# Rotary and sliding-window attention of two layers, rewritten from the rotated q and k to the context

## The diff under test

The sine and cosine parts are no longer added on VectorE: TensorE transposes both into the same PSUM bank and accumulates. k is multiplied by its inverse norm before the tables; q's inverse norm becomes the per-partition scale of the instruction that masks the scores and takes their minimum (q's tables carry a minus sign). The scores of two pairs of heads are made together in both banks, as 64x64 tiles of TensorE, in token order; one mask of two 128x128 tiles is read by VectorE. The exponentials work in place in SBUF. One copy brings out each transposed tile of q and k, and one copy on VectorE brings out the context of two pairs. The order of the steps on each engine is drawn anew (left out here, as are the tables of constants).

```diff
-NR = [2 * QUAD, 3]
+NR = [2 * QUAD, 4]
 NPT = [2 * QUAD, 4]
...
-    tables = np.stack([np.stack([cos * scale * QK_SCALE, cos / scale], 1),
-                       np.stack([sin * scale * QK_SCALE, sin / scale], 1)], 1).astype(np.float32)
+    tables = np.stack([np.stack([cos * scale * -QK_SCALE, cos / scale], 1),
+                       np.stack([sin * scale * -QK_SCALE, sin / scale], 1)], 1).astype(np.float32)
...
-        qz = each("qz", [P, HL // 2, NW, 2, WINDOW])
-        kT = each("kT", [P, HL // 2, NW, WINDOW])
+        qkT = each("qkT", [P, 2, HL // 2, T])
...
                         pool.wait_ge(S["l_raw"][s], l * NU + n + 1)
+                        pool.wait_ge(S["l_rawk"][s], l * NU + n + 1)
...
-                for i in range(NC, len(JOBS)):
-                    s, a, h = JOBS[i]
-                    if i == NC:
-                        pe.wait_ge(L["masks"], 16)
-                    if h % (HL // 2) == 0:
-
-                        need("l_qkT", s, ((a - 1) * NU + (2 * NT if h else NT)) * N_QKT)
-                    if i < NC + NSB:
-                        pe.wait_ge(maxed, NC)
-                    else:
-                        pe.wait_ge(exped, exps_done(i - NSB + 1))
-                    o = ps_s[:, i % NSB, :]
-                    mm(o, identb, mask_local, start=True, stop=False)
-                    for w in range(NW):
-
-                        q, k = qz[s][:, h // 2, w].rearrange("p j q -> p (j q)"), kT[s][:, h // 2]
-                        if w == 0:
-                            mm(o[:, 0:WINDOW], q, k[:, BLOCK_AT[0], :], start=False, stop=False)
-                            continue
-                        lo, hi = sorted((BLOCK_AT[w - 1], BLOCK_AT[w]))
-                        last = mm(o[:, w * P:(w + 1) * P], q, k[:, lo:hi + 1:hi - lo, :], start=False, stop=w == NW - 1)
+                for c in range(NH):
+                    s, l, g = half_of(c)
+                    need("l_qkT", s, l * NU + (g + 1) * NT)
+                    pe.wait_ge(maxed, NC + 2 * c)
+                    for p in range(2):
+                        for t in range(NT):
+                            cols = slice(p * T + t * P, p * T + (t + 1) * P)
+                            for j in range(2):
+                                rows = slice(j * DH, (j + 1) * DH)
+                                for w in range(2):
+                                    to = slice(w * WINDOW, (w + 1) * WINDOW)
+                                    q = qkT[s][rows, 0, 2 * g + p, t * P + w * WINDOW:t * P + (w + 1) * WINDOW]
+                                    key = t * (1 + w) * WINDOW
+                                    last = mm(ps_s[to, j, cols], q, qkT[s][rows, 1, 2 * g + p, key:key + P], start=True, stop=True)
                     last.then_inc(scored, 1)
                     yield
...
-                    pe.wait_ge(kept, i + 1)
-                    if h == 0:
-                        need("l_v_mid", s, 32 * a)
-                    pe.wait_ge(ctx_kept, NQ + i - NC)
-                    if i > NC:
-                        pe.wait_ge(ctx_kept2, i - NC)
-                    pt, of = probT[1][:, i % NPT[1]], slice(h // 2 * P, (h // 2 + 1) * P)
-                    for w in range(NW):
-                        cols = slice(w * P, (w + 1) * P)
-                        last = mm(ps_v[:, cols], vl[s][:, VTILE[w], of], pt[:, cols], start=True, stop=True)
+                for c in range(NH):
+                    s, l, g = half_of(c)
+                    pe.wait_ge(kept, NC + 2 * (c + 1))
+                    if g == 0:
+                        need("l_v_mid", s, 32 * (l + 1))
+                    if c:
+                        pe.wait_ge(ctx_kept2, c)
+                    else:
+                        pe.wait_ge(ctx_kept, NQ)
+                    for p in range(2):
+                        pt, lo = probT[1][:, (NC + 2 * c + p) % NPT[1], :], p * T
+                        for tile, cols, of in ((0, slice(0, P), 0), (NT, slice(P, P + WINDOW), 2 * P),
+                                               (1, slice(P + WINDOW, T), 2 * P + WINDOW)):
+                            for j in range(2):
+                                v = (4 * g + 2 * p + j) * DH
+                                at_q = of + j * P
+                                last = mm(ps_v[j * DH:(j + 1) * DH, lo + cols.start:lo + cols.stop], vl[s][:, tile, v:v + DH],
+                                          pt[:, at_q:at_q + cols.stop - cols.start], start=True, stop=True)
                     last.then_inc(summed, 1)
                     yield
...
+                        need("l_qkT", s, k - 1)
+                    need("l_cos", s, 2 * k + 2)
+                    need("l_sin", s, k + 1)
                     for j in range(HL // 2):
-                        last = nc.tensor.transpose(DB[n % 2][s][:, j * P:(j + 1) * P], rot1[s][:, n, j * P:(j + 1) * P], ident)
+                        cols = slice(j * P, (j + 1) * P)
+                        mm(DB[n % 2][s][:, cols], rot1[s][:, n, cols], ident, start=j == 0, stop=False, is_transpose=True)
+                        last = mm(DB[n % 2][s][:, cols], rot2[s][:, n, cols], ident, start=False, stop=j == HL // 2 - 1,
+                                  is_transpose=True)
                     last.then_inc(S["l_qkT_ps"][s], 1)
...
-                    slot = i % NR[1]
-                    if i >= NC + NR[1]:
-                        act.wait_ge(turned, i - NR[1] + 1)
+                    p, slot = prob[1][:, i % NR[1], :], i % NR[1]
                     act.wait_ge(maxed, i + 1)
-                    for w in range(NW):
-                        cols = slice(w * P, (w + 1) * P)
-                        A(prob[1][:, slot, cols], ps_s[:, i % NSB, cols], ACT.Exp, bias=nmx[1][:, slot, w:w + 1],
-                          accum_out=sums[1][:, slot, w:w + 1]).then_inc(exped, 1)
+                    for b in range(NW):
+                        cols = slice(b * P, (b + 1) * P)
+                        A(p[:, cols], p[:, cols], ACT.Exp, scale=-1.0, bias=nmx[1][:, slot, b:b + 1],
+                          accum_out=sums[1][:, slot, b:b + 1]).then_inc(exped, 1)
                     yield
...
-                for i in range(NC, len(JOBS)):
-                    s, a, h = JOBS[i]
-                    act.wait_ge(summed, sums_done(i + 1))
-                    A(*ctx_half(s, h // 2, 0), ACT.Copy).then_inc(ctx_kept, 1)
-                    yield
...
+                    A(squares[s][:, n % 2, :], DB[QB[n]][s], ACT.Square).then_inc(S["l_sq"][s], 1)
                     A(raw[s][:, n, :], DB[QB[n]][s], ACT.Copy).then_inc(S["l_raw"][s], 1)
-                    A(squares[s][:, n % 2, :], DB[QB[n]][s], ACT.Square).then_inc(S["l_sq"][s], 1)
...
-                    t = n % NT
-                    pairs = slice(n // NT * (HL // 4), (n // NT + 1) * (HL // 4))
-                    A(kT[s][:, pairs, t::NT, :], DB[n % 2][s][:, T:].rearrange("p (a w k) -> p a w k", w=NT, k=WINDOW), ACT.Copy
-                      ).then_inc(S["l_qkT"][s], 1)
-                    yield
-                    for j in range(2):
-                        half = slice(j * DH, (j + 1) * DH)
-                        A(qz[s][half, pairs, t * NT:(t + 1) * NT, j, :],
-                          DB[n % 2][s][half, 0:T].rearrange("p (a w q) -> p a w q", w=NT, q=WINDOW), ACT.Copy
-                          ).then_inc(S["l_qkT"][s], 1)
+                    g, t = n // NT, n % NT
+                    A(qkT[s][:, :, 2 * g:2 * g + 2, t * P:(t + 1) * P],
+                      DB[n % 2][s].rearrange("p (a h t) -> p a h t", a=2, t=P), ACT.Copy).then_inc(S["l_qkT"][s], 1)
                     yield
...
-                    dve.wait_ge(scored, NQ + i - NC + 1)
-                    V_.tensor_reduce(nmx[1][:, i % NR[1], :], ps_s[:, i % NSB, :].rearrange("p (w k) -> p w k", w=NW),
-                                     AX_X, ALU.max, negate=True).then_inc(maxed, 1)
+                    slot, c, p = i % NR[1], (i - NC) // 2, (i - NC) % 2
+                    s, l, g = half_of(c)
+                    dve.wait_ge(scored, NQ + c + 1)
+                    need("l_newton", s, 3 * (2 * l + g + 1))
+                    if i >= NC + NR[1]:
+                        dve.wait_ge(turned, i - NR[1] + 1)
+                    for t in range(NT):
+                        for j in range(2):
+                            b, h = 2 * t + j, 2 * p + j
+                            last = V_.tensor_tensor_reduce(
+                                out=prob[1][:, slot, b * P:(b + 1) * P], in0=ps_s[:, j, p * T + t * P:p * T + (t + 1) * P],
+                                in1=mask_local[:, t * P:(t + 1) * P], scale=rn[s][:, 2 * g + t, h:h + 1], scalar=3.4e38,
+                                op0=ALU.add, op1=ALU.min, accum_out=nmx[1][:, slot, b:b + 1])
+                    last.then_inc(maxed, 1)
                     yield
...
             def ctx_keeps():
-                for i in range(NC, len(JOBS)):
-                    s, a, h = JOBS[i]
```

(97 more changed lines are left out.)

4 lines of the change are left out of this document (1 added, 3 removed).

## The program it belongs to

```python
def _layer(x, wqkv, qs, ksc, wo, lg, lb, w1, b1, w2, b2):   # x: (batch, 256, 128), twice (DEPTH = 2)
    h = shift_token(x)
    q, k, v = jnp.split(h @ wqkv, 3, axis=-1)               # 8 heads of 64
    q, k, v = (to_heads(q), to_heads(k), to_heads(v))
    q = l2norm(q) * qs
    k = l2norm(k) * ksc
    q, k = rotary_xpos(q, k)        # q * cos * scale + rotate_half(q) * sin * scale, k with 1 / scale
    # token i sees the tokens i - 64 to i; softmax of 8 * (q . k)
    o = local_attention(q, k, v)
    o = o.transpose(0, 2, 1, 3).reshape(b, n, INNER)
    x = x + o @ wo
    ...
    return x + h @ w2 + b2          # behind a layer norm and a gated GELU
```

## Where the time went without the edit

| | before |
|---|---|
| median time (3 runs) | 203.94 us |
| the profiled execution's own time; its span | 205.97 us; 204.2 us |
| TensorE matmul busy (PE) | 172.0 us, 84% of the span |
| VectorE busy (DVE) | 146.8 us, 72% |
| ScalarE busy (ACT) | 136.6 us, 67% |
| GpSimd busy (POOL) | 86.4 us, 42% |
| chain that ended last | PE 43%, DVE 30%, ACT 14%, issue 7% |
| copies of transposed q and k (L738, L743), from the timeline | 0.38 us for k, 0.77 us for q's two, per tile |
| four transposes of a q-k tile (L593), from the timeline | 0.60 us |

### Its profile

The page is one execution under the profiler, slowest core; times in us unless marked ns, Lnnn a source line. Parts: engine busy times, 40 slices in busy tenths (PEclk is TensorE's granted clock), DMA queues, the critical chain, the costliest instruction groups (busy, mean ns, idle before and its releaser), DMA issues.

```text
span 204.2 us, 3362 instructions; the slowest of 8 cores (199.8 to 204.2 us)
## 1 busy us (share of the span) xinstructions
PE 172.0 (84%) x1026; PEld 119.6 (59%) x1026; DVE 146.8 (72%) x406; ACT 136.6 (67%) x450; POOL 86.4 (42%) x100
## 2 busy tenths in 40 slices
PE   7899789989999877979747989889588499999774
PEld 4474354557556544865446779544344388987552
DVE  1236887656886999368999664759999999775553
ACT  2237898778779624486646974579299679844663
POOL 7050883653548940046680260066439642440000
PEclk9999999999999996699999999999999969999999
DMA  6999200000000010000020000000200200000000
GB/s 165 270 331 294 107 3 0 0 3 0 2 3 2 2 43 12 0 0 0 2 51 3 0 2 3 0 0 0 51 0 3 53 0 0 2 3 0 0 26 26
DMA packets 2961, 7.46 MB, mean 37 GB/s; under 512 B 512, under 2 KB 1280, under 8 KB 2816
## 3 DMA queue, kind: packets, MB, share of 16 engines
q1 hardware_dynamic: 2656, 6.73, 10.9%
q10 hardware_dynamic: 288, 0.53, 1.1%
HBM read 5.94 MB, written 0.26 MB: 30 GB/s over the span
## 4 chain that ended last, share of the span: by engine, by line
PE 43%; DVE 30%; ACT 14%; issue 7%; DMA 3%; POOL 1%; DVEq 0%; ACTq 0%
PE ps_v L473 6%; PE ps_t L453 6%; PE ps_v L488 5%; DVE rot L942 4%; PE ps_d L552 4%; DVE ss L910 4%; PE ps_s L415 3%; PE ps_d L610 3%; DMA wmod<-in_wmod 3%; PE ps_s L438 3%; ACT prob_causal L643 3%; ACT qz L743 3%; DVE probT L840 3%; DVE prob_causal L816 2%; DVE rot L274 2%
## 5 line engine op out<-in xcount | busy, mean ns | idle before, releaser
L354 POOL TENSOR_TENSOR prob_causal<-prob_causal,inv_causal 128x256 f32<-128x256 f32 (+1 forms) x32 | 25.8, 828 | 23.2 <-DVE inv_causal L847 23.1
L360 POOL TENSOR_TENSOR prob_local<-prob_local,inv_local 128x512 f32<-128x512 f32 x16 | 17.3, 1084 | 41.3 <-DVE inv_local L851 41.3
L643 ACT ACTIVATE prob_causal<-prob_causal,nmx_causal 128x128 f32<-128x128 f32 x64 | 28.3, 444 | 9.6 <-DVE nmx_causal L816 9.6
L370 POOL TENSOR_TENSOR rot<-raw,table 128x512 f32<-128x512 f32 x16 | 22.5, 1407 | 23.7 <-ACT raw L715 23.7
L840 DVE COPY probT<-ps_t 128x384 f32<-128x384 f32 (+1 forms) x40 | 24.3, 608 | 5.9 <-PE ps_t L453 5.3
L653 ACT ACTIVATE prob_local<-ps_s,nmx_local 128x128 f32<-128x128 f32 x64 | 22.6, 367 | 8.2 <-DVE nmx_local L823 8.0
L569 PE MATMUL ps_d<-w_qkv,hs 128*128 128x512 f32 x48 | 24.1, 607 | 2.6 <-DVE hs L879 2.3
L453 PE MATMUL ps_t<-tables,prob_causal 128*128 128x128 f32 x96 | 16.8, 285 | 5.6 <-DVE probT L840 5.1
L453 PEld LDWEIGHTS ps_t<-tables,prob_causal 128*128 128x128 f32 x96 | 10.5, 141 | 15.8 <-issue 13.0
L488 PE MATMUL ps_v<-probT,vl 128*128 128x128 f32 x128 | 17.5, 281 | 2.4 <-DVE probT L840 2.2
L488 PEld LDWEIGHTS ps_v<-probT,vl 128*128 128x128 f32 x128 | 16.1, 195 | 4.3 <-DVE probT L840 2.7
(11 more groups left out here) (116 smaller groups left out, 390.5 us busy)
## 6 DMA issues: line engine op xcount, KB each, us to landing
w_qkv<-in_wqkv SPq DMA_DIRECT2D x1, 1536.0 KB, 13.9
vl<-vl SPq DMA_DIRECT2D x8, 128.0 KB, 2.4
w<-in_w SPq DMA_DIRECT2D x1, 768.0 KB, 16.0
w_v<-in_wv SPq DMA_DIRECT2D x1, 512.0 KB, 8.4
w_oa<-in_wo_a SPq DMA_DIRECT2D x1, 512.0 KB, 9.4
w_ol<-in_wo_l SPq DMA_DIRECT2D x1, 512.0 KB, 14.7
wmod<-in_wmod ACTq DMA_DIRECT2D x1, 384.0 KB, 6.7
w<-in_w SPq DMA_DIRECT2D x1, 384.0 KB, 16.3
```

The lines of the kernel that those rows point to most:

```text
L354: last = nc.gpsimd.tensor_tensor(p, p, inv[0][:, two, t:t + 1].broadcast_to(p.shape), ALU.mult)
L370: nc.gpsimd.tensor_tensor(rot1[s][:, n, :].rearrange("p (a h d) -> p a h d", a=2, d=DH), raw[s][:, n, :].rearrange("p (a h d) -> p a h d", ...
L643: A(p[:, cols], p[:, cols], ACT.Exp, scale=-1.0, bias=nmx[0][:, slot, t:t + 1], accum_out=sums[0][:, slot, t:t + 1]).then_inc(exped, 1)
```

## Timing with the edit

The edit saved 4.3% of the run time.

| | before | after |
|---|---|---|
| median time | 204.2 us (4 runs, 203.74 to 204.51) | 195.47 us (4 runs, 195.29 to 195.60) |
| ratio of times | | 0.957, 95% interval 0.955 to 0.960 |
| the profiled execution's own time; its span | 205.97 us; 204.2 us | 195.6 us; 193.8 us |
| mean granted clock, range over the cores | 0.949 to 0.982 | 0.938 to 0.973 |

The change makes the kernel 8.7 us faster.

The account below looks back on a forecast made before the run. VectorE (making rotated q and k) and TensorE (scores, turns, contexts) were taken as alternating limits. Four stretches, 1 to 2.4 us shorter each, give 4 to 9 us, taken as 5.5 us: 198.5 us, range 190 to 206 us.

Parts of the forecast that it names:

- VectorE limits the stretch where q and k are made: Rotary stage, 150 to 170 us: VectorE was taken as the limit, busy 19.4 of 20 us.
- VectorE ends about 12 us lighter: VectorE in all: additions and scalings of 27.4 us go, scaling k costs 7 us, masked minima 10 us more.
- VectorE would be 20 us lighter where it is the limit: Where rotated q and k are made, VectorE was to lose 20 us of work.
- TensorE's stage hardly moves: Scores, turns and contexts: doubled transposes add 7 us, about given back by missing mask matmuls and 64-wide tiles overlapping in pairs.
- GpSimd's products, now behind the norms, take back most of VectorE's gain: Rotary products on GpSimd, 9.2 us for four tiles, wait for norms and scaled k, beginning some 4 us later.
- each of the four stretches from the first q and k to the scores gets 1 to 2.4 us shorter: From a sequence's first product to its scores: four shorter stretches together gain 4 to 9 us.
- The last one, forecast at 16 us: Second sequence's stretch to its scores: about 16 us was forecast where it had taken 18.4 us.
- The strongest way to the other side, 208 us: GpSimd becomes the limit, each stretch growing by 1 us, about 208 us; slower in all had a chance of 0.25.

## Afterwards

### Why the prediction held, and which of its steps did not

The predicted 198.5 us and the range of 190 to 206 us hold the measured 195.5 us, and the direction was right. The gain was 8.7 us where 5.5 us were forecast. That the number came so near is in part luck, as errors in both directions offset each other. The main cause is VectorE's work where q and k are rotated: the old kernel with nothing but its 16 additions left out (14.1 us of VectorE) took 197.8 us against 205.0 us, 7.2 us less, in its old order. TensorE's shorter scores and contexts come second, at up to 7 us, and the new order of the steps is a condition of the gain.

- **VectorE limits the stretch where q and k are made: right.** The additions alone were worth 7.2 us. In the changed kernel, 25.9 us of VectorE's work put back as idle additions and products cost 27.5 us, of which an estimated 3 us go to a lower clock.
- **VectorE ends about 12 us lighter: right in the sum, 146.8 to 134.6 us, not in all its terms.** The masked minima cost 7.4 us more than the maxima (18.4 against 11.0 us), forecast was 10 us. VectorE's sines grew by 5.5 us (477 to 832 ns each) and the four small steps of the norm shrank by 4.8 us (15.7 to 10.9 us), neither of which the forecast had: the sines now run while GpSimd multiplies for the same tiles, and two of the four norm steps hardly meet its work any more (175 and 244 ns in the mean, from 304 and 583 ns). That VectorE would be 20 us lighter where it is the limit was too much: it is still busy 18.6 of 20 us between 150 and 170 us, with minima of other pairs and longer sines among its work.
- **TensorE's stage hardly moves, the second transposes being paid for by masks and narrower tiles: this step was wrong, as a mis-sized term.** Scores of two pairs went from 2.2 to 2.6 us down to 1.10 us and contexts from 1.8 to 1.15 us, 8 times 1.8 to 2.1 us or 14 to 17 us, where the transposes added about 7 us. TensorE ended 8.6 us lighter (slowest cores; 6.8 us by the medians), of which some 3 us may come without any change of its work, as they did when only the additions were left out. When scores and contexts were lengthened again by idle matmuls, some 9 us of busy time, the kernel took 202.4 us, 7.0 us more. The second transposes stayed in that kernel, so 7 us is an upper bound for the shorter scores and contexts and more than the step is worth as a balance. The 64x64 tiles work four at a time: 32 passes of 128 columns took 1.10 us, while single 128x128 transposes in the same trace follow each other every 0.11 us, which would be an estimated 3.5 us in series. The Trainium skill, TensorEngine Tiling (Array Packing), Theoretical Speedup, has up to 2x where a dimension is 64 or less; taken for both dimensions that is an estimate of up to four times. The trace comes near it with 3.5 / 1.10, about 3.2.
- **GpSimd's products, now behind the norms, take back most of VectorE's gain, and each of the four stretches from the first q and k to the scores gets 1 to 2.4 us shorter: this step failed.** The stretches became 7.7 and 2.6 us shorter in the first layer, and 2.0 us longer and 0.5 us shorter in the second. The last one, forecast at 16 us, took 17.8 us where it had taken 18.4 us. The second layer alone looks as if the wait took back VectorE's gain, but taking the wait away does not bring it out. With that wait taken away (and k's norm left out), the kernel did not become faster but took 204.4 us, 8.9 us more than the changed kernel. GpSimd's products then run into VectorE's norm. An instruction of VectorE on 16 columns, 0.18 us alone, took 1.20 us while a product of GpSimd ran, and the last refinement went from 175 to 617 ns in the mean. In the new order the late start keeps GpSimd out of the way for that time. An order drawn for an early start was not tried, so this shows what the wait is worth in this order, and not that the wait is free in any. By the Trainium skill, SBUF — State Buffer, SBUF: two separate sides, a VectorE instruction with two SBUF inputs and a GpSimd instruction that reads SBUF exclude each other for a whole instruction; the trace agrees: the 1.20 us ended as a product of 1.27 us did. What took back VectorE's gain in its place is argued and not shown by a run of its own: VectorE's new work (minima 7.4 us, scaling of k 6.7 us, longer sines 5.5 us), and that 14.1 us of additions were worth only 7.2 us of time.
- **The strongest way to the other side, 208 us, has softmax products stand between the rotary ones on GpSimd: it can happen, but hangs on the order of the steps.** In the old order the changed kernel took 217.9 us, 22 us more than in the new one. GpSimd's idle time ahead of its rotary products rose from 40.4 to 59.1 us, and TensorE's wait for GpSimd's softmax products from 0.5 to 15.7 us. GpSimd was late there and not full: it was busy 37% of the span. The prediction never spoke of what the order of the steps is worth. The new order by itself gives nothing: with the old work in it, the kernel took 254.3 us.

How the 8.7 us divide is not settled. The additions give 7.2 us alone, in the old kernel, and TensorE's part up to 7 us by what putting it back costs, so the minima, the second transposes or the new waits must give some of that back. That halving the scaling, the joined copies or the new places of the steps are worth anything alone was not tried; three ScalarE copies in place of one, put back together with VectorE's and TensorE's work, gave 33 us, no more than the 34.5 us of the other two put back singly. The lead grows by another 1.7 us behind the last attention (6.7 to 8.4 us), where the diff changes no instruction; that was not explained.

### What to carry to other kernels

When a change takes work from one engine, price every engine that works in the same stretch, TensorE's small tiles too: the part that was called neutral here was worth up to 7 us. A new wait is not a cost in itself: where it held GpSimd off while VectorE did short steps that all wait for, taking it away cost 8.9 us, in an order of steps that was drawn for it. Where the order of steps on each engine is fixed, it belongs to the dependences, so a dependence and the order have to be changed and judged together.

### What the runs showed of the hardware

VectorE and GpSimd hold each other up for whole instructions, and the short ones suffer most: 16 columns took 0.18 us alone and 1.20 us beside a GpSimd product, and a 128x256 product in SBUF, 0.41 us alone, went from 477 to 832 ns in the mean in the changed kernel and back to 566 ns when GpSimd started earlier. 64x64 tiles in fp32, four of them on different rows and columns, took 1.10 us for 32 passes, where 3.5 us is the estimate for them in series from transposes 0.11 us apart. The granted clock differed between the kernels: 0.962 in the mean for the changed kernel (TensorE busy 84% of the span), 0.930 without the wait (81%), 0.912 with VectorE's work put back (77%). TensorE's busy share alone does not settle it, as the old kernel without its additions had 0.982 at 83%.
